# Two units of the last convolution moved ahead of the transforms in every strip

### Which function is being tuned?

```python
def layer(x):                      # result: x + layer(group_norm(x, 32 groups))
    x_0, x_05, x_1 = x[:, :32], x[:, 32:64], x[:, 64:]
    x_0 = group_conv(x_0, conv0_w * gate(mean(x_0)), conv0_b, pad=1)          # 3x3
    Fre = frft2d(x_05, F_h(alpha), F_w(alpha))                               # alpha from an MLP
    Mix = group_conv([Fre.real, Fre.imag], conv05_w * gate(...), conv05_b)   # 1x1
    IFRFT = abs(frft2d(Mix as complex, F_h(-alpha), F_w(-alpha))) / (H * W)
    mix = group_conv([rfft2(x_1).real, rfft2(x_1).imag], conv1_w * gate(...), conv1_b)
    x_1 = irfft2(mix as complex)
    return conv2d([x_0, IFRFT, x_1], conv2_w, pad=1) + conv2_b               # 96 -> 96, 3x3
```

### What does the change do?

In all strips but the last two of a sample (and the two lead-in strips), the first two units of the strip are issued right behind the mixing, ahead of the transforms. Where a strip has a third unit, it alone stays at the end of the strip. The other engines' programs are the same.

```diff
--- before.py
+++ after.py
@@ -884,6 +884,7 @@
                         conjugates_out(*tout)
                         transposes(*tin)
                     else:
+                        products(s, 0, 2)
                         if tout is not None and not back:
                             transforms_out(*tout)
                         if tin is not None:
@@ -896,7 +897,7 @@
                             conjugates_out(*tout)
                         if ahead and s in (MEANS, VARIANCES, LAYERS, SIGMOIDS):
                             mlp(s)
-                        products(s, 0, 3)
+                        products(s, 2, 3)
                 strips(n, step)
```

### What does the profiler show before the change?

The page is one execution under the profiler, slowest core; times in us unless marked ns, Lnnn a source line. Parts: engine busy times, 40 slices in busy tenths (PEclk is TensorE's granted clock), DMA queues, the critical chain, the costliest instruction groups (busy, mean ns, idle before and its releaser), DMA issues.

```text
span 3867.7 us, 152795 instructions
## 1 busy us (share of the span) xinstructions
PE 3610.2 (93%) x53676; PEld 2583.8 (67%) x53676; DVE 2965.9 (77%) x8249; ACT 3007.3 (78%) x6906; POOL 1378.7 (36%) x904
## 2 busy tenths in 40 slices
PE   3789999999999999999999999999999999999877
PEld 2667776767767676676767767676676767767555
DVE  3478887878778788787878778788787878777776
ACT  2588887878878788787878878788787878888774
POOL 1023343433333343343433333343343433333344
PEclk9999999999999999999999999999999999999999
DMA  5788887969878797887969879797887969878654
GB/s 152 222 224 222 248 244 203 263 185 263 235 224 250 200 257 214 241 245 201 268 181 263 236 221 252 202 256 214 242 242 203 265 182 261 237 202 216 189 158 120
DMA packets 798016, 860.58 MB, mean 223 GB/s; under 512 B 63590, under 2 KB 661300, under 8 KB 797172
## 3 DMA queue, kind: packets, MB, share of 16 engines
q1 hardware_dynamic: 797172, 849.82, 78.3%
HBM read 576.81 MB, written 272.76 MB: 220 GB/s over the span
## 4 chain that ended last, share of the span: by engine, by line
PE 76%; ACT 10%; issue 6%; DVE 5%; DMA 2%; POOL 1%; SPq 0%; ACTq 0%; DVEq 0%; POOLq 0%
PE bank L764 34%; PE bank L703 9%; PE bank L726 9%; PE bank L684 7%; PE bank L746 3%; PE bank L714 2%; PE bank L713 2%; PE bank L741 2%; ACT arena L1001 2%; PE bank L693 1%; PE bank L694 1%; PE bank L715 1%; PE bank L743 1%; ACT dr L1040 1%; DMA planes<-arena 1%
## 5 line engine op out<-in xcount | busy, mean ns | idle before, releaser
L764 PE MATMUL bank<-tb,u 96*32 96x256 f32 x27648 | 1616.5, 382 | 18.2 <-DVE arena L1429 17.9
L1172 POOL TENSOR_TENSOR arena<-arena 32x512 f32<-32x512 f32 x512 | 662.6, 1294 | 2362.6 <-ACT arena L1003 2344.5
L764 PEld LDWEIGHTS bank<-tb,u 96*32 96x32 f32 x27648 | 854.4, 109 | 609.6 <-issue 89.1
L1447 DVE SCALAR_TENSOR_TENSOR arena<-dr 96x256 f32<-96x256 f32 x513 | 406.7, 793 | 472.4 <-ACT dr L1021 467.1
L1040 ACT ACTIVATE dr<-bank,b0c 32x128 f32<-32x128 f32 x1024 | 368.2, 360 | 450.5 <-PE bank L726 439.0
L726 PE MATMUL bank<-arena,cur_w 128*32 128x128 f32 x12288 | 452.2, 281 | 148.0 <-ACT arena L992 72.8
L726 PEld LDWEIGHTS bank<-arena,cur_w 128*32 128x32 f32 x12288 | 329.1, 111 | 320.0 <-ACT arena L992 203.9
L703 PE MATMUL bank<-gmat,tsb 128*128 128x256 f32 x2048 | 532.0, 382 | 11.4 <-ACT arena L1029 10.4
L1001 ACT ACTIVATE arena<-bank 32x384 f32<-32x384 f32 x1024 | 492.6, 481 | 39.8 <-PE bank L750 18.8
L1139 POOL TENSOR_TENSOR arena<-arena 128x1024 f32<-128x1024 f32 (+1 forms) x193 | 457.4, 2370 | 59.6 <-POOL arena L1172 58.6
L703 PEld LDWEIGHTS bank<-gmat,tsb 128*128 128x128 f32 x2048 | 384.7, 190 | 75.8 <-issue 25.0
(11 more groups left out here) (160 smaller groups left out, 5948.7 us busy)
## 6 DMA issues: line engine op xcount, KB each, us to landing
planes<-arena SPq DMA_DIRECT2D x512, 320.0 KB, 4.5
stat_raw<-in_x SPq DMA_DIRECT2D x192, 512.0 KB, 5.1
arena<-planes SPq DMA_DIRECT2D x256, 384.0 KB
arena<-in_x SPq DMA_DIRECT2D x704, 128.0 KB, 4.2
arena<-in_x SPq DMA_DIRECT2D x176, 384.0 KB, 4.6
out<-arena SPq DMA_DIRECT2D x176, 384.0 KB, 4.2
arena<-in_x SPq DMA_DIRECT2D x256, 256.0 KB, 3.9
arena<-planes SPq DMA_DIRECT2D x256, 256.0 KB
```

Source lines behind the costliest of these rows:

```text
L764: last = mm(bank[j * G:(j + 1) * G, w * 2 * N:(w + 1) * 2 * N], u2[:, m, dw, third * G:(third + 1) * G], tb[:, g % 2, m, 2 * quarter:2 * q ...
L1172: pool.tensor_tensor(sq[G:2 * G, 0, :], sq[G:2 * G, 0, :], sq[G:2 * G, 1, :], ALU.add).then_inc(sum_sb, 1)
L1447: stt(low[0:C], span(was, 2), -4.0, span(was + 2, 2), ALU.mult, ALU.add).then_inc(low_sb, 1)
```

### How long did it take before?

| | before |
|---|---|
| median of 3 runs | 3878.97 us (3875.39 to 3886.55) |
| profiled execution | 3869.51 us, span 3867.7 us |
| PE busy | 3610.2 us (93%) |
| ACT busy | 3007.3 us (78%) |
| DVE busy | 2965.9 us (77%) |
| POOL busy | 1378.7 us (36%) |
| PE L764 (last convolution) | 1616.5 us in 27648 matmuls |

### Did it help?

Run time went up by 30.3%.

The changed kernel takes 5052.7 us (median of 4 runs, 5035.85 to 5076.32) against 3877.38 us for the kernel before: a ratio of 1.303, 95% interval 1.2972 to 1.3087. It is slower, as forecast, but by 1175 us instead of 900, and outside the range of 4600 to 4950 us.

A forecast was written before the change was run, and what follows sets the result against it. The prediction took TensorE as the limit, with ScalarE only just keeping pace. Waits of 51 + 6 + 4 = 61 us per sample, over fifteen samples about 900 us, gave 4780 us, range 4600 to 4950 us.

The forecast's parts named there:

- a chain of ScalarE's work lost its cover: Before the next first convolution, two-unit strips: ScalarE's bare 2.09 us chain makes TensorE wait about 2.2 us, 23 per sample.
- Strips with three units: At the strip's end: the last unit, 1.29 us, hides part of ScalarE's chain; about 0.9 us remain, 7 strips per sample.
- The start of a batch: Once per eight strips: the first early unit waits for VectorE's windows and fold, about 1 us more, four times per sample.
- The sum of the waits: TensorE's new waits: 51 + 6 + 4 = 61 us per sample, over fifteen samples about 900 us.
- a little: Of today's small waits in the kernel before, a little is absorbed by the new ones; no size given.
- TensorE's clock was taken as that of before: In the forecast time: only waits were added for TensorE, with no term for a changed clock.
- The way to the other side: ScalarE's slack, 0.5 to 0.7 us per strip, starts chain earlier, waits vanish: about 3870 us; faster 0.01, within 0.3% 0.01.

### Why was the prediction right in direction and wrong in size?

**The main cause: a chain of ScalarE's work lost its cover. The prediction had this right.** The changed kernel took 5053 us instead of 3877 us because TensorE stood idle in front of the first convolution of most strips, waiting for ScalarE, and because these gaps also lowered TensorE's clock. The prediction said that no work is removed, and that in strips with two units the end of ScalarE's step (third copy, keeping T, magnitudes, normalising of the next strip's input, 2.09 us) would stand bare in front of the next first convolution, because ScalarE works in program order and the two units behind which it was hidden, 2.80 us, had gone ahead of the transforms. Measured: the chain takes 2.10 us, TensorE waits 2.13 us in such a strip (2.2 forecast), and the first convolution's waits for the normalising are 830 us in all against 95 before. With TensorE's new order kept and ScalarE's magnitudes and normalising put ahead of its copies, these waits were 40 us and the kernel took 4119 instead of 5053 us: 934 of 1175 us, the slower clock's share included, hang on the place of two operations in ScalarE's program. The page "TensorE: Matmul & The Clock Gate" of the Trainium skill states, in the section "Architectural detail: the array is 16× 32×32, not 1× 128×128", that ScalarE and VectorE are strict FIFO; the trace agrees: the 0.60 us normalising, whose input was there, waits behind a copy that idled 2.07 us for the transforms.

**Strips with three units: 0.9 us forecast, 0.70 us measured.** The prediction said that the third unit, which stays behind the transforms, covers its own length of the chain, and it does. With only one unit moved early, so that every strip kept one or two behind the transforms, the waits fell to 282 us and the kernel took 4179 us: what stands behind the transforms counts by its length.

**The start of a batch: about 1 us forecast, 0.81 us measured.** The prediction said that the first early unit of a batch would also wait for VectorE's windows and fold; the fold ends 2.28 us behind the strip's start, as it had read from the trace of before.

**The sum of the waits: about 900 us of growth forecast, 779 us measured** (TensorE's idle time 257.5 to 1036.1 us). The waits themselves came out as summed: 830 us for the normalising and 64 us for VectorE's folds, 894 us in all. But 95 us and 18 us of the same two waits were there in the kernel before, 113 us, which the new ones took the place of; the prediction called this "a little" and put no number on it. Single strips differ from 2.13 us both ways: where the small layers' matmuls stand behind the transforms a gap was 1.34 us, and thirteen others were 3.42 us.

**The step that failed: TensorE's clock was taken as that of before.** The prediction's sum was the old time plus the waits. Every duration of the sum was read at a granted clock of 1.00, and no term was put down for the clock, although the change was expected to open a gap of about 2 us in most strips. The granted clock fell from 0.987 to 0.911, and the same 53676 matmuls were busy for 4011.5 instead of 3610.2 us: 401 us, without which the time would have been about 4652 us, inside the range of 4600 to 4950 us. With matmuls whose results nobody reads put into the gaps, which left the strip at 8.51 us, the clock was 0.981 and the kernel took 4724 instead of 5053 us; so the gaps lower the clock, not the new order, and at least 329 us hang on it. The same page of the Trainium skill says in "What's actually happening" that the throttled state is the default and that activity releases it; the trace agrees, with a clock of 0.50 in the 2.56 us behind a gap and 1.00 again later in that strip. Behind other gaps of the same 2.13 us the clock stayed at 1.00, and the runs do not show what decides.

**The way to the other side**, that ScalarE's 0.5 to 0.7 us of slack in a strip would let the chain start earlier and make the waits vanish, did not come about, as the prediction expected. ScalarE is idle more than before (busy 60% of the span instead of 78%), but its idle time lies ahead of the chain, waiting for the transforms, where it is of no use.

**What stays open.** With ScalarE's and VectorE's orders both fitted to the early units the kernel took 4048 us, still 4.3% or 171 us more than before. TensorE then waited 134 us for VectorE's folds (18 us before), and the VectorE operation at the head of the windows took up to 2.2 us, instead of 0.41 us, where it started beside a GpSimd operation. Whether the early units or the changed orders of the two engines cost these 171 us is not shown.

### What carries over to other kernels?

Work that waits for no other engine can be the cover of a hand-over, that is, it fills the time in which a second engine turns a result into what the first engine needs next. Before such work is moved ahead of the producer, list what the consumer does, in its own program order, between the producer's result and the producer's next start, and price that bare. Here 2.10 us of ScalarE, bare in 23 strips of 32 and partly covered in 7 more, made the kernel 30% slower, together with the slower clock. When a change opens gaps on TensorE, add a term for its clock: here 779 us of new idle time brought 401 us of slower matmuls with it. And when a gap closes, look for the next consumer behind the same result (here VectorE's windows and folds) before promising the whole gain.

### What did the runs show of the hardware that was not expected?

Behind gaps of 2.13 us in TensorE's work the granted clock was 0.50 in part of the strips, and its mean over the kernel was 0.911. The loss does not follow the idle time evenly: TensorE's idle time (the span less its busy time) and the granted clock were 449 us and 0.975 with ScalarE's magnitudes and normalising ahead of its copies, 485 us and 0.975 with one unit early, 641 us and 0.923 with only the normalising ahead of the copies, and 1036 us and 0.911 for the change itself. And matmuls whose results nobody reads, put into the gaps, made the kernel faster, 4724 instead of 5053 us.

A VectorE operation on 96x256 elements took 0.41 us by itself and up to 2.2 us where it started while a GpSimd operation ran. With both engines' orders fitted to the early units, all 264 of its 513 executions over 0.6 us started so.
